# Last layer's argument copies by TensorE for two units, norm read from PSUM, near scores in two banks, four value pairs on GpSimd

## What was changed

The norm reads the convolution from PSUM in four pieces, two on VectorE and two on ScalarE with its slope function (Prelu); epsilon enters in the root. The near scores lie in two banks, of 9 and 6 rows, summed apart and copied by ScalarE and VectorE. GpSimd adds four pairs of weighted neighbours, one more, and its second plain sum comes behind them. In the last layer the copies of unit 3 now also come from TensorE, a second set of repeats; only units 4 and 5 use the queues. The argument products are reordered, and the bias of unit 3 and a wider pack of weights are added on the host. The steps of the last small convolution stand otherwise against close_b and close_c.

```diff
...
-Y_CHUNKS = [(0, MROWS // 2 + 1), (MROWS // 2 + 1, YROWS - MROWS // 2 - 1)]
+Y_CHUNKS = [C1_CHUNKS[0], C1_CHUNKS[2], C1_CHUNKS[4], (CROWS, YROWS - CROWS)]
+Y_BANKS = [C1_BANKS[0], C1_BANKS[2], C1_BANKS[4], C1_BANKS[5]]
...
-TAP_ORDER = [4, 3, 5, 1, 7, 0, 2, 6, 8]
-PAIRED = [3, 5, 7]
-V_ORDER = [0, 1, 3, 5, 8, 7]
+TAP_ORDER = [4, 3, 5, 1, 0, 2, 7, 6, 8]
+BIAS_AFTER = 3
+NEAR_ROWS = [(0, 9), (9, 6)]
+NEAR_BANKS = [7, 6]
+PAIRED = [1, 3, 5, 7]
+V_ORDER = [1, 3, 5, 8, 7]
 SPREAD_BANKS, VALUE_BANKS = [3, 4, 5, 7], [6, 0]
-SPREADS_BEFORE = [[4], [5], [6, 7, 8], [], [], []]
+SPREADS_BEFORE = [[4, 5, 6, 7], [8], [], [], []]
...
-DMA_REP = FIRST_F + 1
+DMA_REP = FIRST_F + 2
 REP_BANKS = [2, 3, 4, 5]
-ARG_BANKS = [6, 6, 6, 0, 2, 3]
-X4_BANKS, F2_BANKS = [0, 6], [4, 2]
-A_BANK, B_BANKS, C_BANKS = 0, [5, 6], [7, 1]
+ARG_BANKS = [6, 6, 6, 2, 0, 3]
+X4_BANKS, F2_BANKS = [2, 6], [4, 2]
+A_BANK, B_BANKS, C_BANKS = 0, [5, 4, 6, 5, 6, 5], [7, 1]
+XH_ORDER = [0, 1, 4, 5, 3]
...
             nc.gpsimd.tensor_tensor(plain[:, :], plain[:, :], mask[:, 0:XW], ALU.mult).then_inc(S["plain_a"], 1)
-            pool.wait_ge(S["plain_a"], 1)
-            nc.gpsimd.tensor_tensor(rows(plain[:, :]), rows(plain[:, :]), inner(PC, 0, XROWS), ALU.add
-                                    ).then_inc(S["plain_ready"], 1)
...
             for k in range(len(PAIRED)):
                 add_pair(k)
+            pool.wait_ge(S["plain_a"], 1)
+            nc.gpsimd.tensor_tensor(rows(plain[:, :]), rows(plain[:, :]), inner(PC, 0, XROWS), ALU.add
+                                    ).then_inc(S["plain_ready"], 1)
...
-            for i in range(3):
-                nc.tensor.matmul(psum[32 * i:32 * i + 32, 7, 0:XW].rearrange("p (r c) -> p r c", c=HALF),
-                                 sel_kb[:, :], inner(PA, 0, XROWS), start=True, stop=False, skip_group_check=True)
+
+            def near_part(i, k, weights, src, start, stop):
+
+                nr = NEAR_ROWS[k][1]
+                return nc.tensor.matmul(psum[32 * i:32 * i + 32, NEAR_BANKS[k], 0:nr * HALF], weights, src, start=start,
+                                        stop=stop, skip_group_check=True)
+
             for n, t in enumerate(TAP_ORDER):
                 u, i = divmod(t, 3)
-                pe.wait_ge(S["prod_ready"], n + 1)
-                last = all(s % 3 != i for s in TAP_ORDER[n + 1:])
-                mm = nc.tensor.matmul(psum[32 * i:32 * i + 32, 7, 0:XW], sel[:, u, :], prod[:, n, :], start=False,
-                                      stop=last, skip_group_check=True)
-            mm.then_inc(S["near_mm"], 1)
-
-            idle(4, 6)
-            pe.wait_ge(S["near_raw"], 1)
+                last = n == TAPS - 1
+                if n == BIAS_AFTER:
+                    for k, (r0, nr) in enumerate(NEAR_ROWS):
+                        for m in range(3):
+                            near_part(m, k, sel_kb[:, :], inner(PA, r0, nr), False, False)
+                for k, (r0, nr) in enumerate(NEAR_ROWS):
+                    pe.wait_ge(S["prod_ready"], n + 1 + (1 if last and k == 1 else 0))
+                    mm = near_part(i, k, sel[:, u, :], prod[:, n, cols(r0, nr)], n < 3,
+                                   all(s % 3 != i for s in TAP_ORDER[n + 1:]))
+                    if last:
+                        mm.then_inc(S["near_mm"], 1)
+
+            idle(3, 3)
             for r in range(NBLKS):
+                if r == 0:
+                    pe.wait_ge(S["near_raw"], 1)
+                if 3 * r == NEAR_ROWS[1][0]:
+                    pe.wait_ge(S["near_low"], 1)
                 mm = nc.tensor.transpose(psum[0:NBLK, 0, r * 96:(r + 1) * 96], near_raw[:, r * NBLK:(r + 1) * NBLK],
                                          ident[0:96, 0:96])
             mm.then_inc(S["near_in"], 1)
...
-                if k == 1:
-                    inverse_turned()
                 for m in SPREADS_BEFORE[k]:
                     spread(m)
-                if k == 3:
+                    if k == 0:
+                        idle(1, VALUE_BANKS[0])
+                    if m == 5:
+                        inverse_turned()
+                if k == 2:
                     inverse_spread()
                 values_of(n)
...
             constants(1)
-            close_b(1)
 
             pe.wait_ge(S["d23_w"], 1)
             w = d23[:, :, :].rearrange("p (o j) m -> p o j m", o=4)
@@ -1031,9 +1052,10 @@
 
             pe.wait_ge(S["f_ready"], 1)
             conv_part(0, 0)
+            close_b(1)
             conv_part(0, 1)
+            conv_part(0, 2)
             close_c(1)
-            conv_part(0, 2)
             conv_part(0, 3).then_inc(S["d2_mm"], 1)
...
             for k, (r0, nr) in enumerate(OUT_CHUNKS):
                 c = cols(r0, nr)
                 pe.wait_ge(S["x4_ready"], k + 1)
-                mm = arguments(FIRST_F + 1, f_weights(FIRST_F + 1), x4, c, c)
-                if k == 1:
-                    mm.then_inc(S["h_mm"], 1)
                 for j in range(4):
-                    mm = repeated(W["f0r"], x4, c, j, c)
+                    mm = repeated(W["f0r"][:, 0:128], x4, c, j, c)
                     if k == 1:
                         mm.then_inc(S["rep_mm"], 1)
             whole = slice(0, CW)
-            arguments(FIRST_F, f_weights(FIRST_F), x4, whole, whole).then_inc(S["h_mm"], 1)
-            pe.wait_ge(S["rep_act"], 2 * FIRST_F + 1)
-            arguments(FIRST_F + 2, f_weights(FIRST_F + 2), x4, whole, whole).then_inc(S["h_mm"], 1)
-            pe.wait_ge(S["rep_dve"], 2 * FIRST_F + 1)
-            arguments(FIRST_F + 3, f_weights(FIRST_F + 3), x4, whole, whole).then_inc(S["h_mm"], 1)
-            pe.wait_ge(S["xh_ready"], FIRST_F + 1)
+            for u in (FIRST_F + 2, FIRST_F):
+                arguments(u, f_weights(u), x4, whole, whole).then_inc(S["h_mm"], 1)
+            pe.wait_ge(S["rep_act"], 2 * FIRST_F + 2)
             pe.wait_ge(S["rep_dve"], 2 * FIRST_F + 2)
-            slopes(FIRST_F, SET_ORDER)
+            for j in range(4):
+                repeated(W["f0r"][:, 128:256], x4, whole, j, whole).then_inc(S["rep_mm"], 1)
+            pe.wait_ge(S["xh_ready"], arguments_ready(FIRST_F + 2))
+            for s in SET_ORDER:
+                if s < DVE_SETS:
+                    pe.wait_ge(S["mask_set"], DVE_SETS * FIRST_F + s + 1)
+                else:
+                    pe.wait_ge(S["sign_set"], FIRST_F + 1)
+                mm = table(FIRST_F, 0, A_BANK, s)
+            mm.then_inc(S["a_mm"], 1)
+            pe.wait_ge(S["xh_dve"], 1)
+            for s in SET_ORDER:
+                table(FIRST_F, 1, B_BANKS[FIRST_F], s)
             constants(FIRST_F)
             close_b(FIRST_F)
-            idle(4, F2_BANKS[0])
-            pe.wait_ge(S["xh_dve"], 1)
+            pe.wait_ge(S["rep_dve"], 2 * FIRST_F + 3)
+            arguments(FIRST_F + 3, f_weights(FIRST_F + 3), x4, whole, whole).then_inc(S["h_mm"], 1)
+            pe.wait_ge(S["rep_act"], 2 * FIRST_F + 3)
+            arguments(FIRST_F + 1, f_weights(FIRST_F + 1), x4, whole, whole).then_inc(S["h_mm"], 1)
+            pe.wait_ge(S["rep_dve"], 2 * FIRST_F + 4)
...
                 close_b(u)
+                if u == FIRST_F + 1:
+                    pe.wait_ge(S["xh_ready"], arguments_ready(u))
+                    pe.wait_ge(S["rep_act"], 2 * u + 2)
                 project(u - 1)
...
-            nc.vector.bn_aggr(norm[:, 0:2], stats[:, :, :].rearrange("p k s -> p (k s)")).then_inc(S["bn"], 1)
+            nc.vector.bn_aggr(moments[:, 0:2], stats[:, :, :].rearrange("p k s -> p (k s)")).then_inc(S["bn"], 1)
             dve.wait_ge(S["bn"], len(C1_CHUNKS) + 1)
-            nc.vector.tensor_copy(moments[:, 0:1], norm[:, 0:1]).then_inc(S["mom"], 1)
-            nc.vector.scalar_tensor_tensor(moments[:, 1:2], norm[:, 0:1], norm[:, 0:1], norm[:, 1:2], ALU.mult, ALU.add
-                                           ).then_inc(S["mom"], 1)
-            mean, neg_var, var, sd, rstd, nbias = (norm[:, n:n + 1] for n in range(2, 8))
+            nc.vector.scalar_tensor_tensor(moments[:, 1:2], moments[:, 0:1], moments[:, 0:1], moments[:, 1:2], ALU.mult,
+                                           ALU.add).then_inc(S["mom"], 1)
+            mean, neg_var, shifted, sd, rstd, nbias = (norm[:, n:n + 1] for n in range(2, 8))
             dve.wait_ge(S["tot_mm"], 1)
             nc.vector.tensor_copy(mean, psum[:, 7, 0:1]).then_inc(S["norm_step"], 1)
             dve.wait_ge(S["norm_step"], 1)
             nc.vector.scalar_tensor_tensor(neg_var, mean, mean, psum[:, 7, 1:2], ALU.mult, ALU.subtract
                                            ).then_inc(S["norm_step"], 1)
-            dve.wait_ge(S["norm_step"], 2)
-            nc.vector.tensor_scalar(var, neg_var, -1.0, EPS, ALU.mult, ALU.add).then_inc(S["norm_step"], 1)
-            nc.vector.tensor_tensor(mean, mean, vcol("c1b"), ALU.add).then_inc(S["norm_step"], 1)
+            nc.vector.tensor_tensor(shifted, mean, vcol("c1b"), ALU.add).then_inc(S["norm_step"], 1)
```

(127 more changed lines are left out.)

## The computation

```
# third layer
out = conv3x3(x, conv1) + b
out = (out - mean) * rsqrt(var + 1e-5);  out = where(out >= 0, out, 0.2 * out)
out1 = conv3x3(out, conv2) + b;  mask = sigmoid(conv3x3(out, mask_w) + b)
xm = out * mask;  q, k, v = 1x1 convolutions of xm (k and v of the padded map)
attn = softmax over the 9 neighbours of sum_c q * k(neighbour)
out = x + out1 * mask + (1 - mask) * sum_9 attn * v(neighbour)
# fourth layer
h = depthwise3x3(wsilu(conv1x1(x, dc0)));  out = conv1x1(h, dc3) + x
f = wsilu(conv1x1(out, ffn0))     # 128 channels; wsilu: A[i] x^2 + B[i] x + C[i], i from 17 breakpoints
f1, f2 = split(f);  out = (conv1x1(f1 + f2, ffn2) + out + x) * quant_step
```

## The kernel as it stood

| | before |
|---|---|
| time, median of 3 | 142.96 us (142.76 to 143.12) |
| the profiled execution's own time | 143.03 us |
| its span, slowest core | 141.1 us (cores 140.3 to 141.1) |
| granted TensorE clock, cores | 0.993 to 1.000 |
| TensorE busy | 125.8 us, 89% |
| VectorE busy | 86.0 us, 61% |
| ScalarE busy | 71.6 us, 51% |
| GpSimd busy | 31.1 us, 22% |
| chain that ended last | TensorE 74%, VectorE 13%, ScalarE 6%, transfers 2% |

### Its profile

One profiled execution on the slowest core, in us unless ns is written; L12 is line 12 of the kernel. 1 busy time (PEld: TensorE's weight loads), 2 busy tenths in 40 slices (PEclk: granted clock), 3 DMA queues, 4 the chain that ended last, 5 costly groups with the idle time before them and its releaser, 6 DMA issues.

```text
span 141.1 us, 3652 instructions; the slowest of 8 cores (140.3 to 141.1 us)
## 1 busy us (share of the span) xinstructions
PE 125.8 (89%) x1544; PEld 71.1 (50%) x1544; DVE 86.0 (61%) x209; ACT 71.6 (51%) x145; POOL 31.1 (22%) x48
## 2 busy tenths in 40 slices
PE   5996698998888889999998969999898979999980
PEld 3643476666334344445445947433377656444540
DVE  6289933084920066685975371693896963699962
ACT  4547860065364669784874444452211841875500
POOL 8728700000000000000000890100193004660000
PEclk9999999999999999999999999999999999999999
DMA  4899950000000000000000000000000000254001
GB/s 120 191 245 323 294 209 5 0 5 2 2 0 5 0 0 0 0 0 0 5 0 0 5 0 5 0 0 5 0 0 0 2 5 5 64 150 132 5 0 57
DMA packets 4367, 6.48 MB, mean 46 GB/s; under 512 B 944, under 2 KB 3104, under 8 KB 4352
## 3 DMA queue, kind: packets, MB, share of 16 engines
q1 hardware_dynamic: 3888, 5.64, 14.2%
q0 software_dynamic: 288, 0.60, 1.5%
q10 hardware_dynamic: 176, 0.02, 0.1%
HBM read 4.85 MB, written 0.20 MB: 36 GB/s over the span
## 4 chain that ended last, share of the span: by engine, by line
PE 74%; DVE 13%; ACT 6%; issue 3%; DMA 2%; DVEq 0%; ACTq 0%
PE psum L708 24%; PE psum L931 7%; PE psum L526 4%; PE psum L889 3%; PE psum L834 3%; PE psum L538 2%; PE psum L787 2%; PE psum L920 2%; PE psum L646 2%; PE psum L1027 2%; PE psum L939 2%; PE psum L532 2%; PE psum L976 2%; PE psum L813 2%; DMA qk_weights<-qk 2%
## 5 line engine op out<-in xcount | busy, mean ns | idle before, releaser
L708 PE MATMUL psum<-keys_and_wv_then_pairs,w_w 128*64 128x392 f32 (+4 forms) x144 | 25.5, 506 | 1.3 <-DVE keys_and_wv_then_pairs L1216 1.1
L475 POOL TENSOR_SCALAR map_c<-keys_and_wv_then_pairs,vectors 32x392 f32<-32x392 f32 (+1 forms) x8 | 6.9, 864 | 61.2 <-DVE keys_and_wv_then_pairs L1253 60.6
L708 PEld LDWEIGHTS psum<-keys_and_wv_then_pairs,w_w 128*64 128x64 f32 x144 | 11.6, 135 | 14.4 <-issue 11.4
L538 PE MATMUL psum<-idle_zeros 128*128 128x256 bf16 x86 | 13.8, 297 | 1.1 <-DVE table_warmer L1081 1.1
L931 PE MATMUL psum<-reached,act_tables 128*32 128x392 f16 (+2 forms) x288 | 12.4, 306 | 0.8 <-ACT argument L1646 0.8
L708 PE MATMUL psum<-keys_and_wv_then_pairs,w_dw 128*64 128x336 f32 (+2 forms) x48 | 8.6, 506 | 2.2 <-DVE keys_and_wv_then_pairs L1187 1.1
L538 PEld LDWEIGHTS psum<-idle_zeros 128*128 128x128 bf16 x86 | 7.9, 105 | 5.2 <-issue 2.8
L1239 DVE TENSOR_SCALAR keys_and_wv_then_pairs<-psum,vectors 64x392 f32<-64x392 f32 (+5 forms) x15 | 8.2, 547 | 2.3 <-PE psum L708 2.2
L931 PEld LDWEIGHTS psum<-reached,act_tables 128*32 128x32 f16 x288 | 6.3, 96 | 5.8 <-DVE reached L1385 1.6
L1572 ACT ACTIVATE keys_and_wv_then_pairs<-psum,vectors 64x392 f32<-64x392 f32 (+5 forms) x15 | 7.8, 517 | 2.9 <-PE psum L708 2.7
L1586 ACT ACTIVATE keys_and_wv_then_pairs<-psum 64x392 f32<-64x392 f32 (+5 forms) x15 | 6.5, 434 | 4.5 <-PE psum L708 4.2
(11 more groups left out here) (208 smaller groups left out, 236.7 us busy)
## 6 DMA issues: line engine op xcount, KB each, us to landing
w_l<-pack_l SPq DMA_DIRECT2D x1, 704.0 KB, 10.5
weighted<-argument SPq DMA_DIRECT2D x6, 98.0 KB, 2.7
weighted<-argument POOLq DMA_DIRECT2D x6, 98.0 KB, 3.0
w_dw<-pack_dw SPq DMA_DIRECT2D x2, 256.0 KB, 8.3
w_gate<-pack_gate SPq DMA_DIRECT2D x1, 464.0 KB, 7.6
x_windows<-xw SPq DMA_DIRECT2D x2, 196.0 KB, 3.0
x_parity<-xp SPq DMA_DIRECT2D x1, 392.0 KB, 5.3
near_products<-xq SPq DMA_DIRECT2D x1, 392.0 KB, 6.6
```

Source lines behind the costliest of these rows:

```text
L475: nc.gpsimd.tensor_scalar(inner(PC, r0, nr)[at:at + 32], src[:, first:first + nr, 1 + q:1 + q + SIDE - 1:2], V[lanes, VCOL["vb"]:VCOL["vb" ...
L538: nc.tensor.matmul(psum[:, bk, 0:IDLE], zeros[:, 0:128], zeros[:, :], start=True, stop=True)
L708: mm = nc.tensor.matmul(psum[MAIN[h], bk, 0:n * SIDE], w[:, x, h, :], maps[h][:, span(h, first, n, entries), x:x + SIDE], start=(x == 0 an ...
```

## Timing with the edit

Change in run time: -0.75%.

The changed kernel takes 141.95 us (141.72 to 142.15, four runs) where the kernel before took 143.04 us beside it: a ratio of 0.9925, interval 0.9905 to 0.9945, or 1.1 us less. The profiled execution took 142.15 us, with a span of 140.3 us on core 5.

The account below looks back on a forecast made before the run. TensorE was taken to bound most of the kernel, though it waits where the change acts. The terms 0.5 + 0.8 + 0 - 0.35 = 0.95 us less gave 142.0 us, range 140.9 to 143.0 us.

Parts of the forecast that it names:

- The norm: Norm chain: dropping the variance step saves about 0.2 us, smaller first tiles read from PSUM about 0.3; 0.5 us together.
- The scores: Near scores: in two banks on two engines, the first part is copied while the second is summed, saving 0.8 us.
- The value pairs: Value pairs: TensorE's last three sums still follow the third GpSimd add, with the same work before it; worth about zero.
- The small convolution: Last layer: interleaving the last small convolution gains 0.15 us, leaving the layer 0.35 us worse instead of 0.5.
- The last layer's second function: Last layer: copies start about 1 us earlier, but VectorE's second unit and two argument products make it 0.5 us worse.
- The waits for transfers: Last layer: the wait for a landing transfer, 0.28 us, is gone after the change.

## Review

### Why the prediction was right in its time and wrong in part of its reasons

The forecast was 142.0 us, and 141.95 was measured. That the two lie so close is partly luck: several terms of the sum missed, and the misses cancelled.

- **The main cause.** Three stretches got shorter on every core: the norm by 0.33 us, the scores by 0.53 us, and the last layer by 0.45 us, through a dropped wait of TensorE. The new order of the last layer's second function cost 0.45 us. That leaves 0.86 us of the measured 1.1 us, inside its interval of 0.8 to 1.4 us; on the core that was slowest before, the last stretch also lost 0.15 us (29.40 to 29.25). But the gains reach the time only with that costly order. With everything but it the kernel took 143.06 us against 143.03 us before; with it, 141.95 us. It cost time alone (143.39 us) and was worth 1.1 us in company, because it keeps the blocks in which TensorE's instructions are brought in away from the copies that the next work waits for.
- **The norm,** put at 0.5 us, gave 0.33 (3.77 to 3.44 us). The chain was right, and the term was sized too high. The root with a bias took 0.30 us where it had taken 0.20, the step that forms the bias 0.38 where it had taken 0.23, and scaling a tile of 112 elements from PSUM 0.38, hardly less than the 0.41 for 252 elements from SBUF.
- **The scores** in two banks, put at 0.8 us, gave 0.53 (12.63 to 12.10 us), again a term sized too high. Splitting the ninth product lengthened the row of products by 0.18 us (5.38 to 5.57), and VectorE could copy the second part only 0.69 us after the last product, when its sum was done.
- **The value pairs,** put at zero, were zero: 11.09 us from the second convolution to the mixed values before and after. The last sums of TensorE still wait for the third of GpSimd's adds.
- **The small convolution.** The step that said that interleaving the last small convolution gains 0.15 us failed. The gain there was 0.45 us and belongs to another line of the diff: sums moved to a free bank, so that TensorE no longer stood 0.78 us for ScalarE. With that alone the kernel took 142.54 us, and the second half of the convolution's output came as early as with the interleaving added (10.00 and 10.03 us after the mixed values).
- **The last layer's second function,** with one more unit copied by TensorE, was put at 0.5 us worse and cost 0.45 us on average over the cores when put in alone. The copies did start 1 us earlier (1.15 us instead of 2.14 us behind the second half of the layer's input); a second unit's copies on VectorE (1.14 us) and two argument products on TensorE (1.58 us) took more than that back.
- **The waits for transfers.** The step that valued the wait for the copies by queue at 0.28 us, from one core of the kernel before, failed. The kernel ends with its slowest of eight cores, and a change of the program's length moves that wait. With nothing changed but 23 more products of TensorE at a place that the work does not wait for, the kernel took 144.19 us, and the copies of unit 4, a unit of the last layer, landed late on seven cores of eight. The split scores bring as many products, and alone made it 143.38 us although they save 0.53 us. In the changed kernel no core waits for a copy, and the last stretch is 29.25 or 29.26 us on all of them.

The mechanism as the traces show it: TensorE's instructions come by transfer, in blocks of 16 KB. On core 7 of the kernel before, the blocks of the last layer began at 112.7, 117.7, 128.5 and 133.6 us, and in all profiles a block there took 0.9 to 1.6 us. A unit's copies count as landed when their last part is. Before, the block began 0.4 to 1.3 us after the last part of unit 4's copies on all eight cores, and it was unit 5's copies, needed later, that had one part 1.2 to 2.1 us behind the others. With 23 more products, the block moved in among unit 4's copies, and on the seven slow cores one part of 32 landed 1.1 to 1.8 us behind the others, while VectorE and ScalarE waited for it. In the changed kernel the block falls between the two units' copies, 0.9 to 1.4 us after unit 4's have landed. The Trainium skill ("Runtime: NRT & Kernel Launch", section "Instruction fetch mechanics") says that instructions are refilled in 16 KiB blocks over a queue of the sequencer's own, and that a crossing is mostly hidden. The trace agrees on the block (0.20 MB in 12 packets); the price seen here, 1.2 us of the kernel's time, was paid by copies that were under way beside it.

What stays open: the trace doesn't tell on which transfer engine a block or a part moves, so that the late part shared its engine with the block is argued and not shown. In the slow kernels some cores escaped: core 2 with the 23 products, cores 0 and 2 with all but the last layer's order, and six cores with the split scores alone. On these the block began at most 0.6 us before the next to last part of unit 4's copies by GpSimd had landed, or after it; on the fifteen late cores it began 0.2 to 1.7 us before. The ranges overlap, so the time of the block doesn't decide it alone. A run that lengthens the kernel without the costly order, until the block has passed the copies again, would test the account from the other side; there is none.

### What to carry to other kernels

Read what a part is worth on all cores and in the company it will have: a part that costs 0.45 us alone was worth 1.1 us together with the rest, since it took late transfers off the path of the slowest cores. Where transfers land within a few tenths of a microsecond of being needed, treat the length of the longest program as part of the timing, and give them slack before shortening what lies ahead. A list of buffers or banks in a diff can drop a wait that no comment names; look for the wait lines first.

### What the runs showed that was not expected

- 23 idle products at the start, in time that nobody waited for, cost 1.16 us at the end of a kernel of 143 us.
- Shortening the scores by 0.53 us on all cores made the kernel 0.25% slower (143.38 us); in the profiled execution two cores of eight got one part of a copy late.
- With units 4 and 5 copied at different times, and one unit less by the queues, the stretch from mixed values to output agreed within 0.01 us on eight cores; before, it spread over 0.36 us.
